# Multi-head attention scores as one product per tile from stacked high and low parts of q and k

## What was changed

Each group's rotated q and k (one at a time, in `QP`) are split into a high part (ScalarE) and a low part (GpSimd). For every head, six transfers within the chip's SBUF, issued by SP, write stacks of 96 rows: q as high, high, low and k as high, low, high; one matmul of 96 rows then holds all three partial products. A 97th row holds the minus maxima on the q side (written by one more transfer, issued by ScalarE) and ones on the k side, so that the transposed scores with their maximum are also one matmul. There is one matmul for each head and tile, 64 a sequence for the scores and 64 for the transposed ones. Each has one bank: scores alternate between banks 0 and 1, transposed ones between 2 and 3, and maxima and exponentials go bank by bank. The scores of group g + 1 are spread as 4, 6, 6 and 0 tiles over the four steps of g; in the first sequence the 16 tiles of group 0 go ahead of the steps. The projection units have two banks (4 and 7) and stand at other steps; V of tile 1 is made in step 0. The denominators are two parts for every group (the last group had three). The layer norm's input of the next sequence lies in the weight stage's memory.

```diff
-UNITS = [("V", 2), ("Q", 2), ("K", 2), ("V", 3), ("O", 0), ("Q", 3), ("K", 3), ("O", 1),
-         ("O", 2), ("Q", 4), ("K", 4), ("O", 3), ("Q", 5), ("K", 5), ("V", 4), ("V", 5)]
-STEPS = len(UNITS)
...
+UNITS = [(0, "V", 1), (0, "V", 2), (1, "Q", 2), (2, "K", 2), (3, "V", 3), (4, "O", 0), (5, "Q", 3), (6, "K", 3),
+         (7, "O", 1), (8, "O", 2), (9, "Q", 4), (10, "K", 4), (11, "O", 3), (13, "Q", 5), (14, "K", 5), (15, "V", 4)]
+LATE = (1, 5)
+UNIT_BANK = (4, 7)
+STEPS = 16
+TILES = HG * TT
+S_TILES = [range(0, 4), range(4, 10), range(10, 16), range(0)]
...
-        SUMB = at_arena("probability_sums", 26624, (HG, S))
-        QK = at_arena("rotated_qk", 28672, (KC, 2, S))
-        MR = nc.alloc_sbuf_tensor_at("minus_max_rows", [P, S], F32R, offset=work_at + 4 * 10240)[:]
...
+        SPLIT = [[r(26624 + 1024 * x + 512 * part, S) for part in range(2)] for x in range(2)]
+        QT = [r(28672, HG, S), nc.alloc_sbuf_tensor_at("q_stacks", [P, HG, S], F32R, offset=work_at)[:]]
+        KT = [r(30720, HG, S), nc.alloc_sbuf_tensor_at("k_stacks", [P, HG, S], F32R, offset=work_at + 4 * 10240)[:]]
+        XLN_C = STAGE[:].rearrange("p a (t d) -> p (a t) d", d=D)
+        MM = sb("minus_max", [P, TILES], F32R)
...
+            def stacks(n, g):
+                turn = KC * n + g
+                slot = g % 2
+                sp.wait_ge(c_lo, 2 * turn + 2)
+                for h in range(HG):
+                    rows = slice(HD * h, HD * h + HD)
+                    for x, (dst, parts) in enumerate(((QT[slot], (0, 0, 1)), (KT[slot], (0, 1, 0)))):
+                        for i, part in enumerate(parts):
+                            sp.dma_start(dst[HD * i:HD * i + HD, h].bitcast(F32), SPLIT[x][part][rows].bitcast(F32)).then_inc(c_stack[x][h], 16)
...
+                if first:
+                    stacks(n, 0)
+                    sp.wait_ge(res_done, TT * seq(PC, 0))
+                    sp.wait_ge(t_done, KC * (seq(PC, 0) + 1))
+                stacks(n, 1)
+                load_ln(*nxt, XLN_C)
                 if not first:
                     denominators(n - 1, KC - 1)
+                stacks(n, 2)
                 denominators(n, 0)
+                stacks(n, 3)
...
-                    pool.tensor_tensor(ROT[x], ROT[x], SIN_T, ALU.mult).then_inc(c_rsin, 1)
+                    pool.tensor_tensor(ROT, ROT, SIN_T, ALU.mult).then_inc(c_rsin, 1)
                     pool.wait_ge(c_rsin, u + 1)
-                    pool.tensor_tensor(QK[:, i % KC, x], QK[:, i % KC, x], ROT[x], ALU.add).then_inc(c_rope, 1)
+                    pool.tensor_tensor(QP, QP, ROT, ALU.add).then_inc(c_rope, 1)
+                def low(i, x):
+                    hi, lo = SPLIT[x]
+                    pool.wait_ge(c_hi, 2 * KC * n + 2 * i + x + 1)
+                    pool.tensor_tensor(lo, QP, hi.bitcast(F32), ALU.subtract).then_inc(c_lo, 1)
...
+                    pool.wait_ge(c_pv, STEPS * n + TT * g + 1)
+                    pool.tensor_tensor(PT[:, 0, heads], PT[:, 0, heads], PT[:, 1, heads], ALU.add).then_inc(c_s01, 1)
...
-                def maximum(c, pair):
-                    g, t = c // TT + 1, c % TT
-                    half = slice(2 * pair, 2 * pair + 2)
-                    bank = 2 * ring_pair(("S", c, pair))
-                    if t == 0 and pair == 0:
-                        since(dve, c_mm, KC * n + g - 1)
-                    dve.wait_ge(c_s, 2 * STEPS * n + 2 * (c + TT) + pair + 1)
-                    dve.reduce_max(MX1[:, g % 2, t, half], PS[:, bank:bank + 2, :], AX.X).then_inc(c_max, 1)
...
+                def maximum(g, e):
+                    turn = KC * n + g
+                    if e == 0:
+                        since(dve, c_mm, turn - 1)
+                    dve.wait_ge(c_s, TILES * turn + e + 1)
+                    dve.reduce_max(MX1[:, g % 2, e:e + 1], PS[:, e % 2, :], AX.X).then_inc(c_max, 1)
...
+                def high(i, x):
+                    turn = KC * n + i
+                    act.wait_ge(c_rope, 2 * turn + x + 1)
+                    for h in range(HG):
+                        since(act, c_stack[x][h], 48 * turn)
+                    act.activation(SPLIT[x][0], QP, ACT.Identity).then_inc(c_hi, 1)
...
+                def stack_m(g):
+                    turn = KC * n + g
+                    act.wait_ge(c_mt, turn + 1)
+                    since(act, c_mrow, 16 * turn)
+                    act.activation(MROW[:], PS[0:TILES, 0, 0:P], ACT.Identity).then_inc(c_mr, 1)
+                    act.wait_ge(c_mr, turn + 1)
+                    act.dma_start(QT[g % 2][96:97].bitcast(F32).rearrange("o h (s i) -> o (h s) i", i=P), MROW[:].bitcast(F32)).then_inc(c_mrow, 16)
...
-                    act.activation(PT[:, t, 2 * pair:2 * pair + 2], PS[:, bank:bank + 2, :], ACT.Exp, scale=SCALE1).then_inc(c_exp, 1)
+                        since(act, (c_o01, c_s01, c_sum, c_s23)[t], turn * (1, 2, 1, 2)[t])
+                    act.activation(PT[:, t, h], PS[:, 2 + h % 2, :], ACT.Exp, scale=SCALE1).then_inc(c_exp, 1)
...
-                def scores(g, t, bank):
-                    pe.wait_ge(c_rope, 2 * (KC * n + g) + 2)
-                    q, k = QK[:, g % KC, 0], QK[:, g % KC, 1]
-                    for h in range(HG):
-                        rows = slice(HD * h, HD * h + HD)
-                        mm = pe.matmul(PS[:, bank[h // 2] + h % 2, :], q[rows, P * t:P * t + P], k[rows, :], start=True, stop=True)
-                        if h % 2:
-                            mm.then_inc(c_s, 1)
-                def scores_t(g, t, bank):
-                    if t == 0:
-                        pe.wait_ge(c_mr, KC * n + g + 1)
-                    q, k = QK[:, g, 0], QK[:, g, 1]
-                    for h in range(HG):
-                        rows = slice(HD * h, HD * h + HD)
-                        pe.matmul(PS[:, bank[h // 2] + h % 2, :], k[rows, P * t:P * t + P], q[rows, :], start=True, stop=False)
-                    for h in range(HG):
-                        rows = slice(HD * h, HD * h + HD)
-                        mm = pe.matmul(PS[:, bank[h // 2] + h % 2, :], ONES_R[rows, :], MR[rows, :], start=False, stop=True)
-                        if h % 2:
-                            mm.then_inc(c_st, 1)
...
+                def scores(g, e):
+                    turn, (h, s) = KC * n + g, divmod(e, TT)
+                    slot = g % 2
+                    if s == 0:
+                        pe.wait_ge(c_stack[0][h], 48 * (turn + 1))
+                        pe.wait_ge(c_stack[1][h], 48 * (turn + 1))
+                    if e == 0:
+                        since(pe, c_mr, turn)
+                    if e < 2 and g == 3:
+                        pe.wait_ge(y_rdy, KC * seq(phase, n + 1) + KC)
+                    since(pe, c_max, TILES * turn + e - 1)
+                    pe.matmul(PS[:, e % 2, :], QT[slot][0:96, h, P * s:P * s + P], KT[slot][0:96, h], start=True, stop=True).then_inc(c_s, 1)
...
+                def scores_t(c, h):
+                    g, t = divmod(c, TT)
+                    slot = g % 2
+                    if t == 0 and h == 0:
+                        pe.wait_ge(c_mrow, 16 * (KC * n + g + 1))
+                    since(pe, c_exp, STEPS * TT * n + HG * c + h - 1)
+                    pe.matmul(PS[:, 2 + h % 2, :], KT[slot][0:97, h, P * t:P * t + P], QT[slot][0:97, h], start=True, stop=True).then_inc(c_st, 1)
...
-                    for t in range(TT):
-                        mm = pe.transpose(PS[:, bank, P * t:P * t + P].bitcast(F32R), MMZ[:, t].rearrange("p h d -> p (h d)"), ID_R[:])
-                    mm.then_inc(c_mt, 1)
+                    pe.transpose(PS[0:TILES, 0, 0:P].bitcast(F32R), MM[:], ID_R[:]).then_inc(c_mt, 1)
...
+                    for e in range(TILES):
+                        scores(0, e)
+                    transpose_m(0)
...
+                    scores_t(c, 0)
+                    scores_t(c, 1)
+                    if c == 8:
+                        transpose_next(range(2, KC))
+                    for u in units_at(c, False):
+                        unit_part(u, range(2))
+                    if t in (1, 2):
+                        for e in tiles[:2]:
+                            scores(g + 1, e)
+                    if t == 3 and not (last and g == KC - 1):
+                        transpose_m(g + 1)
+                    scores_t(c, 2)
+                    scores_t(c, 3)
+                    if c == 7:
+                        transpose_next(range(2))
+                    for u in units_at(c, False):
+                        unit_part(u, range(2, KC))
+                    for e in tiles[2:4] if t else tiles[:2]:
+                        scores(g + 1, e)
                     if c > 0:
                         attend(n, c - 1)
                     elif not first:
                         attend(n - 1, STEPS - 1)
-                        denominators(n - 1, KC - 1, pair_free(("D", -1)))
-                    if t == 1 and g > 0:
```

(217 more changed lines are left out.)

255 lines of the change are left out of this document (109 added, 146 removed).

## The program it belongs to

```python
# x: (8, 512, 512) f32. Block 0 (attention + MLP), then block 1:
xn = layer_norm(x, norm1_g, norm1_b) * (1 + scale_msa[:, None, :]) + shift_msa[:, None, :]
q = (xn @ Wq).reshape(B, N, H, D).transpose(0, 2, 1, 3)      # H = 16 heads of D = 32
k = (xn @ Wk).reshape(B, N, H, D).transpose(0, 2, 1, 3)
v = (xn @ Wv).reshape(B, N, H, D).transpose(0, 2, 1, 3)
q = q * cos + rotate_half(q) * sin
k = k * cos + rotate_half(k) * sin
attn = jnp.einsum('bhnd,bhmd->bhnm', q, k) * scale
attn = jax.nn.softmax(attn, axis=-1)
out = jnp.einsum('bhnm,bhmd->bhnd', attn, v)
out = out.transpose(0, 2, 1, 3).reshape(B, N, C) @ Wo
x = x + gate_msa[:, None, :] * out
xn = layer_norm(x, norm2_g, norm2_b) * (1 + scale_mlp[:, None, :]) + shift_mlp[:, None, :]
x = x + gate_mlp[:, None, :] * (gelu(xn @ W1, approximate=False) @ W2)
```

## Baseline

| what | us |
|---|---|
| median of three runs | 3006.5 |
| the profiled execution: its own time | 3001.12 |
| the profiled execution: span | 2999.3 |
| PE busy, all phases | 2884.8 (96%) |
| DVE busy / ACT busy / POOL busy | 1239.0 / 950.9 / 685.7 |
| the denominators' ones products, L1404, both groups (PE busy) | 73.5 |
| the transposes of minus the maximum, L1410 (PE busy, 128 of them) | 17.0 |
| row maxima of two banks, L816, 256 of them (DVE busy) | 301.4, one 1.219 |
| exponentials of two banks, L1056, 256 of them (ACT busy) | 248.3, one 1.023 |

### One profiled run, no edit

How to read it: one execution, slowest core, us unless ns; L and a number is a source line. 1 busy time by engine, 2 the same in 40 slices (tenths; PEclk the granted TensorE clock), 3 DMA queues, 4 the chain that set the end, 5 groups by cost and what they waited for, 6 DMA issues and landing times.

```text
span 2999.3 us, 39206 instructions
## 1 busy us (share of the span) xinstructions
PE 2884.8 (96%) x14845; PEld 2035.8 (68%) x14845; DVE 1239.0 (41%) x1910; ACT 950.9 (32%) x1415; POOL 685.7 (23%) x441
## 2 busy tenths in 40 slices
PE   7999999999999999989999999999989999999998
PEld 5888887788888888744444444444437888888887
DVE  5444544532222222455665556556554322122121
ACT  1232232233323333224333333343342222222221
POOL 0010000011101111044555445454450000000000
PEclk9999999999999999999999999999999999999999
DMA  5312113411001111110011010110114110111100
GB/s 201 134 46 91 45 45 118 141 53 46 14 32 45 45 45 56 46 46 26 9 57 39 25 53 11 53 57 7 57 44 141 67 46 0 45 45 45 45 32 15
DMA packets 107148, 162.73 MB, mean 54 GB/s; under 512 B 17488, under 2 KB 34104, under 8 KB 107080
## 3 DMA queue, kind: packets, MB, share of 16 engines
q1 hardware_dynamic: 107080, 161.80, 15.9%
HBM read 127.62 MB, written 33.88 MB: 54 GB/s over the span
## 4 chain that ended last, share of the span: by engine, by line
PE 88%; DVE 4%; issue 2%; ACT 2%; DMA 1%; POOL 1%; SPq 1%; DVEq 0%; ACTq 0%; POOLq 0%
PE psum L1104 25%; PE psum L1106 23%; PE psum L1105 23%; PE psum L1374 4%; PE psum L1363 4%; PE psum L1391 4%; PE psum L1404 2%; PE psum L1156 2%; PE psum L1377 1%; DVE row_max_heads L816 1%; DVE pe_operands L760 1%; PE psum L1128 1%; ACT work L939 1%; DVE pe_operands L660 1%; POOL work L490 1%
## 5 line engine op out<-in xcount | busy, mean ns | idle before, releaser
L1104 PE MATMUL psum<-pe_operands 128*128 128x512 f32 x3200 | 1289.7, 403 | 31.3 <-DVE pe_operands L760 11.7
L1106 PE MATMUL psum<-pe_operands 128*128 128x512 f32 x3200 | 1253.2, 392 | 0.0
L1105 PE MATMUL psum<-pe_operands 128*128 128x512 f32 x3200 | 1252.5, 391 | 0.0
L1104 PEld LDWEIGHTS psum<-pe_operands 128*128 128x128 f32 x3200 | 603.2, 188 | 327.8 <-issue 152.7
L1106 PEld LDWEIGHTS psum<-pe_operands 128*128 128x128 f32 x3200 | 603.5, 189 | 129.9
L1105 PEld LDWEIGHTS psum<-pe_operands 128*128 128x128 f32 x3200 | 604.3, 189 | 114.8
L760 DVE TENSOR_TENSOR pe_operands<-work,pe_operands 128x512 fp32r<-128x512 f32 x256 | 187.6, 733 | 1014.2 <-ACT pe_operands L997 1014.2
L816 DVE TENSOR_REDUCE row_max_heads<-psum 128x2 f32<-128x1024 f32 x256 | 301.4, 1219 | 241.9 <-PE psum L1363 240.9
L1056 ACT ACTIVATE probabilities_T<-psum 128x1024 f32<-128x1024 f32 x256 | 248.3, 1023 | 462.4 <-PE psum L1377 462.4
L490 POOL TENSOR_TENSOR work<-work 128x512 f32<-128x512 f32 x128 | 174.4, 1380 | 735.5 <-DVE work L787 403.5
L994 ACT ACTIVATE work<-psum 128x512 f32<-128x512 f32 x128 | 76.6, 598 | 471.8 <-PE psum L1106 471.8
(11 more groups left out here) (98 smaller groups left out, 1751.2 us busy)
## 6 DMA issues: line engine op xcount, KB each, us to landing
work<-in_x SPq DMA_DIRECT2D x16, 1024.0 KB, 6.3
work<-x_after_a SPq DMA_DIRECT2D x16, 1024.0 KB, 6.7
weight_stage<-in_W SPq DMA_DIRECT2D x64, 256.0 KB, 3.0
work<-x_after_b SPq DMA_DIRECT2D x16, 1024.0 KB, 5.5
work<-x_after_c SPq DMA_DIRECT2D x16, 1024.0 KB, 5.6
conditioning_weights<-in_Wc SPq DMA_DIRECT2D x6, 2048.0 KB, 12.1
work<-gates SPq DMA_DIRECT2D x32, 256.0 KB, 6.2
x_after_a<-work SPq DMA_DIRECT2D x8, 1024.0 KB, 4.3
```

The lines of the kernel that those rows point to most:

```text
L1104: pe.matmul(out, xh, wh, start=start, stop=False)
L1105: pe.matmul(out, xh, wl, start=False, stop=False)
L1106: return pe.matmul(out, xl, wh, start=False, stop=stop)
```

## On the chip

New time over old: 1.036, so slower.

The kernel after takes 3114.98 us (median of four runs, 3113.25 to 3116.69) against 3005.76 us before. The ratio is 1.036, with a 95% interval of 1.0345 to 1.0381: slower by 109 us. The profiled execution took 3114.26 us, with a span of 3112.2 us.

A forecast was written before the change was run, and what follows sets the result against it. The prediction took TensorE to bound phase PC, busy 119.55 of 124 us in one sequence. From 3006.5 us, minus 111 saved, plus 24 of waits and 12 of start, it reached about 2931 us; predicted 2930, range 2865 to 2990.

The forecast's parts named there:

- the term for the waits: Phase PC: the way from a group's last exponential to first scores of the group after next adds 3 us a sequence, 24 us.
- The saved matmul time: Phase PC: 0.70 us saved in each of 128 steps, plus fewer maximum transposes and denominator parts, together 111 us.
- The start: Phase PC's start gets longer by stacks, then 16 tiles paced by VectorE at about 0.66 us: 12 us.
- GpSimd's added work: Low parts and more sums on GpSimd in phase PC: some 79 us in about 108 a sequence, which still fits.
- The strongest way to the other side: Transfers 5 us late in each of 32 groups, SP issuing 24 in a row: 160 us, about 3043 us; slower 0.11.

## Review

### Why the prediction was wrong

The prediction was 2930 us (2865 to 2990), 75 us faster, from 111 us of matmul time saved, 24 us of new waits and 12 us of a longer start. The kernel got 109 us slower.

**The main cause** is that TensorE waits for the stacks at 30 of the 32 groups, 95 us in total, since SP issues the transfers one behind another. Six have to be out before head 0's first scores; at 0.63 us each and 1.5 us behind the last, the first tile stands 5.3 us behind k's low part, and TensorE has nothing else to do for 3.2 us on average (12.8 us a sequence of 133). With the transfers left out in seven of eight sequences the kernel took 3016.9 us for 3115.0. With a third of them the first tile stood 2.8 us behind and the kernel took 3036.2. With all of them, but three issued 1.3 us earlier, it stood 3.9 us behind and the kernel took 3085.3.

**The step that failed** was the term for the waits: "the way from the last exponential of a group over high part, low part and 24 transfers to the first scores of the group after next is about as long as the half step that TensorE has for it", priced at 3 us a sequence. The way was listed but not added up. No price was set on an issue by SP, though six of them stand in this way. In one group of the trace the last exponential ends at 1807.7 us, and the first tile starts at 1815.9: 8.2 us, of which the six issues are 3.8, the way behind them 1.5, and high and low part with the pause of 0.9 us before them the rest. TensorE's own work lasted to 1811.9, 4.2 us, so the two were not about as long but 4.0 us apart. The pause is a wait for GpSimd's rotation of k, so in this group the exponentials weren't what released the way at all. Measured, TensorE's idle time rose from 4.45 to 18.5 us a sequence, 12.8 of it at these waits, so the term was about 14 us.

**A term was missing.** The 20 waits of 3.1 to 5.1 us were each followed by matmuls at half clock, as were two of the three of 2.2 to 2.7 us. The prediction priced all at the clock of before. In one sequence TensorE was busy for 114.5 us at a granted clock of 0.94; without the transfers the same instructions took 108.4 us at 1.00, 6.0 us less. Over the phase the clock was 0.92, so other sequences lost more. A kernel that did ten unneeded matmuls ahead of each of these waits ran 27 us faster, which shows that the share is real and at least that large.

**The saved matmul time was right in kind and too large in size.** Where nothing interrupts them a pair of the new products costs 0.47 us, as was reckoned from the spacing of 0.235. Without the transfers and at a clock of 1.00 TensorE was busy for 108.4 us of a sequence, against 118.55 before: 10.1 us, some 81 us over eight sequences, where the prediction had 111 (13.9 a sequence). In that sequence the 128 new products took 37.5 us, 0.29 us each (from each start to the next matmul's start, or to its own end where TensorE then idles), 7 us more than at 0.235; worked out in the same way, the old ones with what they added to the weight products beside them had cost some 4 us more than reckoned too.

The three account for one sequence, window by window: 14.1 + 6.0 - 10.1 is 10.0 us, the difference of 133 and 123. In the mean of the last six intervals it is 11.5 (133.6 for 122.1).

**The start** was priced at 12 us, and the first transposed scores come 11.5 us later. What wasn't priced is that the first sequence, which had been short of work (114.3 us), pays as well: 136.3. About half of these 22 us is idle time of TensorE (9.8 us in 114 before, 21.2 in 136 after); the rest is its clock, 0.88 for 1.00, and more work in the interval.

GpSimd's added work was sized well (77.9 us a sequence, 79 forecast).

**The strongest way to the other side** was named rightly, transfers late in 32 groups because SP issues 24 in a row, with 3043 us and a chance of 0.11 for slower. Its own terms don't give that time, though: 3006.5 - 111 + 160 + 12 is 3067.5. It had the waits too long (5 us in 32 groups, measured 3.2 in 30) and left out the clock and the smaller saving; and its chance was far too low for a way whose length had not been added up.

**What stays open:** without the transfers the kernel still isn't faster than before (ratio 1.0037). A sequence in the middle is 3.9 us shorter (118.2 for 122.1), while the first one, which kept its transfers in this run and has more work in the interval, is 14.7 us longer, and the start costs about 11. In that run TensorE waits 36.4 us for row maxima in 21 places, 20 of them at the third tile of a group. In one such place of its trace VectorE is late with the first tile's maximum, since it finishes a low part of the attention's output first, and the third tile needs that tile's bank. Whether more banks for the scores or another order on VectorE would remove these waits was not tried; nor were fewer and larger transfers, or half of them issued by another engine.

### What to carry to other kernels

When operands come to TensorE by on-chip transfers, write down the whole way from the last instruction that makes the data to the first matmul, with the issue of every transfer that stands ahead of it, and compare it with the matmuls that are left to do in that time. Many small transfers on one queue cost their issue in a row even where the DMA engines are mostly idle (0.30 busy here). Waits on TensorE of 3 to 5 us were here paid a second time through the clock, so a saving in matmuls that opens such waits can turn around: 10 us a sequence saved, 14 us of waits and 6 us or more of clock added.

### What the runs showed of the hardware

- SP took 0.63 us for each issue of a transfer of 32 rows and 64 KB within SBUF, whether 24 (15.09 us), 12 (7.49 us) or 8 (4.96 us) stood in a row. The first matmul started 1.5 us after the end of the last issue that it needed, in all three.
- After 4.00 us without matmuls, the eight matmul records of `attend` took 1.94 us, after 2.67 us 1.89 us; at full clock they took 1.07 us. After waits of 1.5 us they were at full clock in the kernel after, and in the run with a third of the transfers in eight of 13 places. The records of the granted clock have only its two levels, 1.2 and 2.4 GHz, and the mean of the span fell to 0.963. The Trainium skill, page "TensorE: Matmul & The Clock Gate", section "HAM oscillation — how this bites in real kernels", shows the same picture, a matmul stream that falls back to the low clock at every wait for a DMA. These traces agree for the 20 waits of 3.1 to 5.1 us in the kernel after, and not for the seven of 1.3 to 1.5 us, which full clock followed.
- Matmuls of 96 or 97 rows and 512 columns had the spacing of the 128-row ones, 0.235 us, where they followed one another without a wait (a pair 0.47 us before its neighbour).
